# Attention among landmarks: pairs of images with 32 keys per query, values in block-diagonal tiles, outputs formed turned

**Profile.** One profiled execution on the slowest core, in us unless ns is written; L12 is line 12 of the kernel. 1 busy time (PEld: TensorE's weight loads), 2 busy tenths in 40 slices (PEclk: granted clock), 3 DMA queues, 4 the chain that ended last, 5 costly groups with the idle time before them and its releaser, 6 DMA issues. The chain is left out here.

```text
span 1590.7 us, 32698 instructions
## 1 busy us (share of the span) xinstructions
PE 1451.4 (91%) x12350; PEld 938.1 (59%) x12350; DVE 1210.0 (76%) x2359; ACT 952.5 (60%) x2340; POOL 587.9 (37%) x612
## 2 busy tenths in 40 slices
PE   3699499999999999999878888699999799999997
PEld 2388267776766677777656666566665344444443
DVE  8898467777777777777715265369998899999996
ACT  7798378787888888787723143378885233233331
POOL 1000145544455555444500000037777533333332
PEclk9699689999999999999987899899999999999999
DMA  3033522333333332333262064457874344444443
GB/s 97 6 91 97 174 82 98 98 106 111 115 111 99 98 98 98 98 106 105 86 219 82 14 213 146 142 172 219 218 209 127 93 96 103 101 98 107 99 100 86
DMA packets 238093, 183.75 MB, mean 116 GB/s; under 512 B 168560, under 2 KB 169968, under 8 KB 237936
## 3 DMA queue, kind: packets, MB, share of 16 engines
q1 hardware_dynamic: 237936, 181.66, 39.8%
HBM read 94.37 MB, written 59.97 MB: 97 GB/s over the span
## 5 line engine op out<-in xcount | busy, mean ns | idle before, releaser
L1218 PE MATMUL al_ps<-w,al_xT 128*128 128x512 f32 (+2 forms) x1024 | 352.6, 498 | 0.0
L1218 PEld LDWEIGHTS al_ps<-w,al_xT 128*128 128x128 f32 x1024 | 193.1, 194 | 127.5 <-issue 107.3
L2376 POOL TENSOR_TENSOR ff_zq<-ff_z,ff_back 128x1024 bf16<-128x1024 fp8e4 x64 | 122.5, 1915 | 210.9 <-DVE ff_z L2400 210.9
L2342 ACT ACTIVATE ff_sg<-af_ps 128x1024 f32<-128x1024 f32 x64 | 65.5, 1024 | 148.8 <-PE af_ps L2425 148.8
L911 POOL TENSOR_TENSOR al_qv<-al_qv,al_qe 128x512 f32<-128x512 f32 x48 | 63.1, 1314 | 220.7 <-PE al_ps L1281 220.7
L2425 PE MATMUL af_ps<-wuT,xqT 128*128 128x512 bf16 x512 | 122.4, 382 | 6.8 <-DVE ff_z L2392 4.9
L2446 PE MATMUL af_ps<-wdT,ff_zT 128*128 128x512 bf16 x512 | 122.4, 382 | 5.6 <-DMA ff_zT<-ff_zq 5.6
L2425 PE MATMUL af_ps<-wgT,xqT 128*128 128x512 bf16 x512 | 121.9, 381 | 1.8 <-ACT ff_sg L2342 1.8
L2196 PE MATMUL af_ps<-ag_w,ag_aT 128*128 128x512 f32 x256 | 112.6, 593 | 1.7 <-ACT af_ps L2032 1.7
L896 POOL TENSOR_TENSOR al_qk<-al_r 128x512 f32<-128x512 f32 x64 | 82.4, 1288 | 69.3 <-DVE al_r L1093 69.0
L1045 ACT ACTIVATE al_p<-al_ps,al_mx 128x64 f32<-128x64 f32 x512 | 107.8, 355 | 0.0
(11 more groups left out here) (329 smaller groups left out, 3269.4 us busy)
## 6 DMA issues: line engine op xcount, KB each, us to landing
al_hx<-h_s SPq DMA_DIRECT2D x36, 256.0 KB, 2.7
o_s<-al_o SPq DMA_DIRECT2D x32, 272.0 KB, 2.2
h_s<-tk_w SPq DMA_DIRECT2D x16, 512.0 KB, 3.8
v_s<-al_v SPq DMA_DIRECT2D x32, 256.0 KB, 2.3
k_s<-al_kT SPq DMA_DIRECT2D x32, 256.0 KB, 2.4
q_s<-al_qT SPq DMA_DIRECT2D x32, 256.0 KB, 2.7
lt_k<-k_s SPq DMA_DIRECT2D x16, 512.0 KB, 4.9
lt_v<-v_s SPq DMA_DIRECT2D x16, 512.0 KB, 3.7
```

The lines of the kernel that those rows point to most:

```text
L1218: ins = pe.matmul(out, xT[:, T, k], w[:, k, cols], start=False, stop=True, skip_group_check=True)
L2376: pool.tensor_tensor(zq[:, u].rearrange("p (k s) -> p k s", s=QB), z8[:, u].rearrange("p (k s) -> p k s", s=QB), back[:, u, :, None].to_br ...
```

**Old kernel.**

| | us |
|---|---|
| median of 3 runs | 1593.46 (1586.12 to 1595.72) |
| the profiled execution | 1592.48 |
| its span, first to last instruction | 1590.7 |
| `landmark_attention` within the span | 809.5 to 907.9 |

**Computes.**

```python
lq, lk, lv = jnp.split(lmf @ w_lm_qkv + b_lm_qkv, 3, axis=-1)   # lmf: (B, 16, 512)
lq, lk, lv = map(_split_heads, (lq, lk, lv))                    # 32 heads of 16
lm_mask = blk[:, None] >= blk[None, :]                          # blk = landmark // 4
la = _masked_softmax(jnp.einsum('bhqd,bhkd->bhqk', lq, lk) * scale, lm_mask)
lo = jnp.einsum('bhqk,bhkd->bhqd', la, lv).transpose(0, 2, 1, 3).reshape(B, NL, D)
lmf = lmf + lo @ w_lm_out + b_lm_out
l2q = _split_heads(lmf @ w_l2t_q + b_l2t_q)
```

**Modification.** Queries, keys and masks are handled for pairs of images, 32 rows, in place of 128 rows. There are 8 pairs, 4 in each half `R`.

- The keys are projected before the queries (`COLS`), and the spreading into `la_kbd` waits for the 4 key copies only.
- Scores are formed in 32x32 tiles of the array: 32 features, 32 queries of a pair, 64 columns (32 keys for an even and an odd head). Both halves and all 32 heads are formed at once: 1024 scores per partition and half. The mask fills 256 columns of a bank and is given to the array 8 times.
- The sum of the softmax is a reduction on VectorE, and the probabilities are divided before they are turned. The column of ones is gone.
- Values are projected in tiles 128x32, each with the 32 rows of a pair as weights and 128 value columns of `w` picked in runs of 16 (`wv`). They come out with 4 groups of heads on 4 groups of 32 partitions. VectorE writes them with their bias into `la_vbd`, 32 partitions at a time, 8 instructions; GpSimd has zeroed `la_vbd` at the start of the stage.
- 16 transposes of 128x128 in place of 64. The value matmuls take `la_vbd` as weights and the turned probabilities as moving data, so that outputs come out with features on partitions. The 8 transposes of outputs, the quotient and the matmuls `stream` are gone.
- `la_wo` is loaded with its rows in the new order, in 4 transfers of 32 partitions; the value bias comes in 8 small ones in this stage and no longer in `attention_local`.

```diff
-        v = sb("v", [P, 2, H, DH + 1])
-        p = sb("p", [P, 2, 4, 512])
-        pT = sb("pT", [P, 2, 4, 512])
+        vbd = sb("vbd", [P, PAIRS, 8, 4, DH])
+        p = sb("p", [P, 2, 4, 8, QB])
+        pT = sb("pT", [P, 2, 8, P])
...
+        COLS = [KC, KC + 1, KC + 2, KC + 3, 0, 1, 2, 3]
+        TURN, ATT = (2, 4), (6, 7)
...
-            sp.dma_start(wo[:], A["L0_attn_w_lm_out"].rearrange("(c p) n -> p c n", p=P)).then_inc(s_w2, 16)
+            for h4 in range(4):
+                for x in range(2):
+                    sp.dma_start(bv[QB * h4:QB * (h4 + 1), :, x],
+                                 bias[h4 // 2, h4 % 2, :, x].partition_broadcast(QB)).then_inc(s_bv, 16)
+            for cc in range(KC):
+                sp.dma_start(wo[QB * cc:QB * (cc + 1)],
+                             A["L0_attn_w_lm_out"][cc * P:(cc + 1) * P].rearrange("(g q) n -> q g n", q=QB)
+                             ).then_inc(s_w2, 16)
...
+            pool.memset(vbd[:], 0.0).then_inc(s_zero, 1)
...
             for R in range(2):
+                act.wait_ge(s_sub, R + 1)
+                act.activation(p[:, R], p[:, R], ACT.Exp).then_inc(s_exp, 1)
+            for R in range(2):
+                act.wait_ge(s_pt, R + 1)
+                act.activation(pT[:, R].rearrange("p q t -> p (q t)"),
+                               ps[:, TURN[R]:TURN[R] + 2].rearrange("p b n -> p (b n)"), ACT.Copy).then_inc(s_pta, 1)
...
-            dve.wait_ge(s_qk, 2 * KC)
+            dve.wait_ge(s_qk, KC)
...
+            def normalised(R):
+
+                dve.wait_ge(s_exp, R + 1)
+                x = p[:, R].rearrange("p g h s -> p (g h) s")
+                dve.tensor_reduce(tot[:, R], x, AX.X, ALU.add).then_inc(s_sum, 1)
+                dve.wait_ge(s_sum, R + 1)
+                dve.reciprocal(tot[:, R], tot[:, R]).then_inc(s_rec, 1)
+                dve.wait_ge(s_rec, R + 1)
+                dve.tensor_tensor(x, x, tot[:, R, :, None].to_broadcast([P, H, QB]), ALU.mult).then_inc(s_norm, 1)
...
+            shifted(0)
+            shifted(1)
+            normalised(0)
+            normalised(1)
+            dve.wait_ge(s_bv, 128)
+            dve.wait_ge(s_zero, 1)
+            values(0)
+            values(1)
...
+            for R in range(2):
+                for cc in range(KC):
+                    for j in range(4):
+                        for g in range(4):
+                            rows = slice(32 * g, 32 * g + 32)
+                            ins = pe.matmul(ps[QB * j:QB * j + QB, 4 * R + g, cc * 64:cc * 64 + 64],
+                                            qkT[rows, cc, R * P + QB * j:R * P + QB * (j + 1)],
+                                            kbd[rows, cc, R, :, QB * j:QB * (j + 1)], start=False, stop=True,
+                                            skip_group_check=True)
+                ins.then_inc(s_s, 1)
+            pe.wait_ge(s_sub, 1)
+            for R in range(2):
+                for j in range(4):
+                    for k in range(KC):
+                        for h4 in range(4):
+                            ins = pe.matmul(ps[QB * h4:QB * (h4 + 1), R, j * P:(j + 1) * P],
+                                            K.lmfT[:, k, R * P + QB * j:R * P + QB * (j + 1)],
+                                            wv[:, k, h4 // 2, h4 % 2],
+                                            start=(k == 0), stop=(k == KC - 1), skip_group_check=True)
                 ins.then_inc(s_v_p, 1)
...
-                    if g < 3:
-                        stream(4 * u + 1 + g)
...
+            for R in range(2):
+                pe.wait_ge(s_pta, R + 1)
+                pe.wait_ge(s_v, R + 1)
+                for j in range(4):
                     for g in range(4):
+                        for x in range(2):
+                            ins = pe.matmul(ps[64 * x:64 * x + 64, ATT[R], g * P + QB * j:g * P + QB * (j + 1)],
+                                            vbd[:, 4 * R + j, 2 * g + x].rearrange("p h d -> p (h d)"),
+                                            pT[:, R, 2 * g + x, QB * j:QB * (j + 1)], start=True, stop=True)
```

More of the change, by code:

```diff
@@ L67, in shape_constants @@
     c["rvalid"] = blk > 0
-    same = (p // NL)[:, None] == (p // NL)[None, :]
-    c["lmask"] = np.where(same & ((p // M)[:, None] >= (p // M)[None, :]), 0.0, NEG)
+    pair, key = p % QB, np.arange(QB)
+    same = (pair // NL)[:, None] == (key // NL)[None, :]
+    c["lmask"] = np.where(same & ((pair // M)[:, None] >= (key // M)[None, :]), 0.0, NEG)
     c["iota_a"] = np.tile(np.arange(64), (P, 1))
@@ L1446, in _, with shifted @@
-            maxima(0)
-            for n in range(4):
-                if n < 3:
-                    maxima(n + 1)
-                outputs(n)
-            dve.wait_ge(s_w2, 64)
+            def shifted(R):
+                dve.wait_ge(s_s, R + 1)
+                x = ps[:, 4 * R:4 * R + 4, 0:256].rearrange("p g (h s) -> p g h s", s=QB)
+                dve.tensor_reduce(mx[:, R].rearrange("p (g h) -> p g h", g=4), x, AX.X, ALU.max).then_inc(s_mx, 1)
+                dve.wait_ge(s_mx, R + 1)
+                dve.tensor_tensor(p[:, R], x, mx[:, R].rearrange("p (g h) -> p g h", g=4)[:, :, :, None].to_broadcast(
+                    [P, 4, 8, QB]), ALU.subtract).then_inc(s_sub, 1)
@@ L1519, in _ @@
-            for R in range(2):
-                pe.wait_ge(s_lo, 4)
-                for k in range(KC):
-                    ins = pe.transpose(ps[:, R, k * P:(k + 1) * P], lo[:, R, k * P:(k + 1) * P], ident)
-                ins.then_inc(s_lot, 1)
+            pe.wait_ge(s_set, 2)
+            for n in (KC, 2 * KC):
+                pe.wait_ge(s_qk, n)
+                for g in range(4):
+                    pe.matmul(ps[:, 2 * KC - n + g, 0:256], K.identb[:], mask[:].rearrange("p a k -> p (a k)"),
+                              start=True, stop=False, skip_group_check=True)
@@ new lines, in _ @@
+            pe.wait_ge(s_kbd, 1)
+            for R in range(2):
+                for cc in range(KC):
+                    for j in range(4):
+                        for g in range(4):
+                            rows = slice(32 * g, 32 * g + 32)
[4 more added lines that the diff above has]
+                ins.then_inc(s_s, 1)
@@ L1533, in _ @@
                 for k in range(KC):
-                    ins = pe.matmul(ps[:, m, 0:ROWS], wq[:, k, m * P:(m + 1) * P], K.lmfT[:, k],
+                    ins = pe.matmul(ps[:, 4 + m, 0:ROWS], wq[:, k, m * P:(m + 1) * P], K.lmfT[:, k],
                                     start=(k == 0), stop=(k == KC - 1))
```

154 lines of the change are left out of this document (45 added, 109 removed).

**After the run.** Run time went down by 2.5%.

The changed kernel takes 1551.2 us (median of 4 runs, 1547.61 to 1558.81), the kernel before 1591.99 us beside it. The ratio is 0.975, 95% interval 0.9727 to 0.9773: 2.5% faster. The forecast was 1553.6 us, range 1546 to 1568.

A forecast was written before the change was run, and what follows sets the result against it. TensorE was held late in the middle part, half of it at the lower clock; VectorE's 15.5 us would bound it next. Savings of 36.0 and 41.7 us gave 38.9: 1592.5 - 38.9 = 1553.6 us, range 1546 to 1568.

The forecast's parts named there:

- Start of the scores: Changed stage, after the last query copy: keys copied first, half the masks remaining, so scores start at 827.2 us.
- Score records: TensorE's scores: 256 records at 19 ns, 2.4 us for each half, done at 829.7 and 832.1 us.
- VectorE as the bound: Softmax and additions between scores and value matmuls: VectorE's chain of 15.5 us, from 829.7 to 845.2, sets the end.
- a sign of being wrong: VectorE's additions into la_vbd: 0.62 us each was expected; over 0.7 us each would show the forecast wrong.
- Value projection: TensorE after the scores: 256 records of 0.107 us, four tiles sharing the array, 6.8 us, done at 838.9.
- Transposes: TensorE's turning of probabilities: 16 records in 1.91 us for each half, ending at 840.8 and 842.7 us.
- The clock: TensorE after the value projection: saving 36.0 us at clock 0.50, 41.7 at the upper clock; middle taken, 38.9.
- The lower clock all through: Rival: TensorE's clock falls at the scores; saving 25.3 us, 1567.2 us in all; chance 0.13.
- Tiles in a row: Rival: small tiles do not share the array; saving 8.8 us, 1583.7 us; chance 0.05, with other losses leaving under 1%.
- The price per record: Rival: 640 small records cost more each, through supply or PSUM banks; at 0.12 us, 1611.2 us in all; chance 0.03.
- Picked columns: Rival: projection data in runs of 16 elements moves at half speed; saving 35.4 us, 1557.1 us, within the forecast's band.
- Hidden edits: The la_vbd fill, bias loads, la_wo loads and next loads all come in time; the bias load leaving attention_local saves nothing.

The follow-up runs named there:

- first profile: Profiled execution of the changed kernel in its first measurement, slowest of its four runs: 1558.81 us; the kernel's ratio to before is 0.975.
- e1: The changed kernel run and profiled again with nothing edited; ratio 0.974 to the kernel before.
- e6: Changed kernel with queries projected before keys, so la_kbd waits for the last copy; ratio 0.974 to the kernel before.
- e5: Changed kernel with value projection matmuls ordered so that those into one tile of 32 columns follow each other; ratio 0.9773 to the kernel before.
- e9: Changed kernel with two extra loads of 1 MB, read by nobody, issued when the scores are done; ratio 0.9755 to the kernel before.
- e11: Changed kernel with ScalarE copying half the values into la_vbd, value bias added to outputs, next weights loaded late; ratio 0.9736 to the kernel before.
- e10: Changed kernel with GpSimd zeroing la_vbd only after VectorE's two small instructions; one execution, 1549.17 us.
- e2: Changed kernel with loads of the next weights waiting for the end of the value matmuls; ratio 0.9717 to the kernel before.
- e3: Changed kernel with the next weights and the next stage's first keys and values loaded after the value matmuls; ratio 0.9731 to the kernel before.
- e4: Changed kernel with score matmuls ordered so that those of one 32x32 tile follow each other; ratio 0.9736 to the kernel before.
- e7: Changed kernel with 12 matmuls of unread result put between the scores of the two halves; ratio 0.9732 to the kernel before.
- e8: The kernel before without its 12 matmuls `stream`; ratio 0.9981 to the kernel before.

**Why the prediction was right or wrong.**

The sign and the size were right, and so was the main mechanism: dense blocks gone, small tiles that share the array, VectorE as the engine that ends last. The medians differ by 1591.99 - 1551.2 = 40.8 us, where 38.9 had been forecast. The step on the clock, the sizes of score records and transposes, the additions and one missing wait were wrong, in directions that partly cancelled, so that the total came this close is luck in part.

- *Start of the scores.* Forecast 17.6 us into the stage (809.6 to 827.2); the first profile has 17.47, e1 17.65. e6 shows that key-first order carries 2.0 us of it.
- *Score records.* The term was 19 ns, from tiles 32x64 with 128 columns. They took 10.7. Nothing was won by it, since the burst then waited 1.7 to 2.2 us for instructions, and the second half's scores were done 5.05 us after the start in e1, where 4.9 had been forecast (827.2 to 832.1). That is one error covering another: the term for supply was missing from the sum and stood only as part of a rival.
- *VectorE as the bound.* Right: the value matmuls wait for the additions in eight of the eleven profiles (not in e5, e9 and e11), and e11, which takes four of them away, starts `wo` 2.2 to 2.7 us earlier from the first score on. The chain was forecast at 15.5 us and took 16.9 in the first profile. Of the difference 0.85 is the gap at the second maximum, and 0.64 is that eight additions took 5.60 and not 4.96: they follow each other at 0.70 us, not at the 0.62 of the earlier trace rows, which is at the edge of what the forecast had named as a sign of being wrong.
- *Value projection.* 6.8 us forecast, 7.52 in e10 and e11, 8.3 with its gaps in the first profile and 8.57 in e1, part of it at the lower clock. At the upper clock a record takes 29 ns. The forecast's 0.107 us for a record alone was also set a little low: half of 7.17 / 32 is 0.112, a quarter of which is 28 ns. So the four tiles share the array nearly fully (e5: 61 ns).
- *Transposes.* Mis-sized: each is one record, so there are 16 records for both halves, 1.97 us in all, where 3.8 had been summed. The old kernel's 64 transposes stood as 64 records in the same view; I had doubled them like matmuls.
- *The clock.* This step failed. The sum took the middle between a clock that stays up and one at 0.50 from the end of the value projection on, because small matmuls and transposes had run at 0.50 before. In seven of the eleven profiles (e2, e3, e4, e5, e7, e10, e11) it stayed at 1.00 from 820 us to the end of `la_wo`'s product. In the other four it fell to 0.50, each time in or up to 1.3 us behind an idle time put down to issue: 2.92 us in the first profile, 2.06 in e1, 1.89 in e6, 2.51 in e9. Small matmuls and transposes alone did not bring it down in those seven. Yet an idle time of 2.18 us in e2 did not either, so what decides stays open. Only in the first profile did it reach `la_wo`'s product, which took 7.17 us in all others. For a clock that is up at the end the sum was a saving of 41.7 to the product, 43.3 with the product; e1 has 80.18 - 39.28 = 40.9 and 42.5 (8.77 before, 7.17 now). The middle that I took, 38.9, was low for the usual run and high for the first profile (37.3, and 35.9 with its slower product).
- *Rivals.* The lower clock all through did not come, only stretches of it. Tiles in a row needs the order of e4 and e5, and even then costs less than was worked out. The price per record exists as waits at packet boundaries, of 0.3 to 2.9 us each, far from the 91 ns a record at which nothing would be saved. Picked columns: the projection at 29 ns a record leaves no room for half speed.
- *Hidden edits.* `la_wo` and the bias were in time in every profile, as forecast: no wait for them appears. In the next stage TensorE waits 3.2 us in all for `lt_k` in the first profile, 2.6 in the kernel before. The bias load that left `attention_local` had been put at nothing. The changed stage starts at 806.2 to 810.2 us in the eleven profiles, at 809.6 and 809.2 in the two of the old kernel (e8 is the other), so it may have given up to about 1 us; that is not shown.

Supply of instructions is shown as the cause of the idle times by four things together: their lengths change between executions of one program (e1), they move with the count of instructions put ahead (e7), they appear where other traffic delays a packet (e9), and they vanish when records are slow (e4). The time from a packet's movement to the next record behind a stop, 2.2 to 2.9 us in the profiles above, was read off and not tested.

**What to carry to other kernels.**

Count what a stage does per useful element before counting instructions: blocks of 128 keys, of which at most 16 are useful, cost the old kernel four times the scores, copies and transposes of blocks of 32. Small tiles pay only if neighbouring matmuls use different tiles of the array, and a burst of them has to be budgeted with its instructions: 128 f32 records, with their weight loads, are one packet, the packets came no closer than some 3.3 us in these profiles, and a large load that is issued just before the next one is due can stop TensorE for 2 to 3 us. When an engine's stage shrinks, ask which one ends last next: here it was VectorE, and an idle ScalarE could take a part of its work.

**What the runs showed of the hardware.**

- Score records in 32x32 tiles follow each other at 10.7 ns (233 in 2.50 us), below the 19 ns of the old trace's nearest row. The Trainium skill, page "TensorE: Matmul & The Clock Gate", section "Wait — 56ns, not 53.3ns?", says that matmuls never start closer than about 25 ns. These small tiles do, as long as neighbours lie in different tiles of the array (33 ns in e4, where they do not), and the measurement decides.
- TensorE needs a packet of 16 KB on its instruction queue for every 128 records with their weight loads, and waits 1.7 to 2.2 us when it has run through 233 records in 2.5 us (nine profiles), even with no other DMA under way (e3). The Trainium skill, page "Runtime: NRT & Kernel Launch", section "Instruction fetch mechanics", describes refills in blocks of 256 instructions and holds the cost of crossing a block as mostly hidden. The block's size agrees with the 128 pairs; that it is hidden does not hold here, and the measurements decide.
- A fill of 4096 elements on GpSimd (3.51 us) held two VectorE instructions of 0.17 and 0.29 us for 3.49 and 3.55 us. The Trainium skill, page "SBUF — State Buffer", section "SBUF: two separate sides", tells of a port pair that the two engines share and that one of them holds for a whole instruction; e10 agrees.
